# A transformer layer in one kernel: each side of all heads in a tile of its own, row tiles filled eight partitions apart, and a new order of the work

## The chip, the cores and the metric

The kernel runs on one core of a Trainium2 chip. The metric is the device time of one execution in microseconds. Before the change the median of three runs is 259.22 us (259.1 to 260.18).

## The reference

One pre-norm layer over x of 8 x 256 x 256 (batch, position, channel), with 16 heads of 16 channels:

```python
qkv = layernorm(x) @ w_qkv + b_qkv          # per head: q, k, v of 16 channels
cos, sin = sin_cach, cos_cach               # (swapped, as given)
q = q * cos + rotate_half(q) * sin          # rotate_half: (-second half, first half)
k = k * cos + rotate_half(k) * sin
logits = where(causal, q @ k.T / 4, -9e15)
x = x + softmax(logits) @ v @ w_o + b_o
w_t = clip(round(weight / (mean|weight| + 1e-10)), -1, 1) * mean|weight|
x = x + layernorm(x) @ w_t.T + bias
```

## The kernel before

The kernel handles the eight batches one after another, but with several in flight, and the order of the work on each engine is written out by hand: five long lists of calls, one for each engine (SP for transfers, GpSimd, ScalarE, VectorE, TensorE). Every engine works through its list in order and waits on semaphores, so a call that waits holds up all that stand behind it. Letters name a batch's stage; a call such as `maxima(4, 2)` is step 2 of batch 4.

For each batch z the stages are these. Statistics (VectorE), deviation (GpSimd, L377 to L387) and normalisation (ScalarE, L566) give xn, which TensorE transposes. The transposed xn is split into a high part in fp32r (`xn_high`, ScalarE) and the rest (`xn_low`, VectorE, L865), and `qk_project(z, s)` (L1092) multiplies them with the split weights, three matmuls for one product, into two PSUM banks. Before the change bank and first index are r, the parity of the head: a bank holds q and k (index w) of eight heads, with the two sides of the rotation in partitions 0 to 63 and 64 to 127.

`rope_products(z, r)` (L804) reads a bank: `rope_c` (L814) is the product with one table, 128 partitions and 256 columns for each w; `rope_s` (L817) is the product with the other table, and as it has to land on the other side, each half of the partitions is an instruction of its own, 64 x 256, with the sign in the table. `rope_sum(z, engine, r)` (L251, L255) adds the two, always on GpSimd. `high_parts(z, r)` (L546, L550) rounds the result to fp32r on ScalarE, and `low_parts(z, engine, r)` (L257, L261) takes the rest on VectorE, q and k as two instructions of 128 x 256. The tile `parts` has four slots of 256 columns for each r: 0 and 3 the high parts of q and k, 1 the low part of k, 2 that of q. There is one such tile; `high_parts` of the next batch waits until all transfers of the batch before have landed.

The scores need q and k with the head's channels on the partitions. So SP moves the parts into a row tile `qk_rows` (one of three slots), in three transfers of 256 KB for each r (`move`, L276 to L280): 16 groups of eight partitions of `parts` become 16 partitions of the row tile, each 16 KB long. The three products that make up q times k (high with high, high with low, low with high) are the three row sets, three partitions apart within the 48 rows of a half of 64 partitions:

```python
HIGH = slice(0, 4, 3)
MOVED = (HIGH, slice(0, 2), slice(2, 4))
qk_rows[z % SLOTS][ROWS * r + part:ROWS * r + PROD:GROUPS]   # <- parts[:, r, MOVED[part], :]
```

Below them stand five constant rows for each half: three that mask strips of 64 keys, and two that take the split row maxima, negated, which `move_maxima` (L292 to L298) brings in. The constant rows are loaded once (`spare`), converted to fp32r on GpSimd (L426) and copied into all three slots by `load_rows` (L268), 80 KB each. `scores(a, m)` (L1121) waits for all six transfers of its batch (`rows_in`), puts the diagonal mask down (L1137) and multiplies rows (L1143, 51 rows of contraction); VectorE's `maxima` (L831, L836) reads the banks; `split_maxima`, a transpose on TensorE (L1149), a copy on ScalarE (`max_t_copy`) and `move_maxima` bring the maxima into the rows; `scores_t` (L1157, L1168, 53 rows) computes the transposed scores with the maxima subtracted, `exps` (ScalarE, L558) their exponentials, `causal` (GpSimd, L395) the triangle, `values` (L1173, L1192) the product with v. Then come the division (`normalise_attention`), the output projection (`attn_project`), the residual, the second norm, the ternary layer (`ternary_linear`) and the store by SP. `v_project`, the maxima transpose and `qk_project(z, 0)` share one PSUM bank (`a1_ps`), as the arguments behind their batch numbers say, which are further waits. The ternary weights are made once by VectorE (`ternary_sum`, `ternary_weights`, L773 to L798).

## Time and profile before

| | before |
|---|---|
| median of three runs | 259.22 us |
| the profiled execution | 257.38 us |
| its span, first to last instruction | 255.3 us |
| TensorE matmul busy | 197.3 us |
| VectorE busy | 173.6 us |
| ScalarE busy | 108.6 us |
| GpSimd busy | 111.9 us |
| mean granted TensorE clock | 0.872 of full |
| moved by transfers | 19.88 MB in 15638 packets |

The profile is one execution, taken by the hardware profiler; its rows are in the last section before the prediction. PE is TensorE's matmul, PEld its weight load, DVE is VectorE, ACT ScalarE, POOL GpSimd, SP the engine that issues transfers (SPq its queue). A row of a group gives its line, engine, operation, output and inputs, shape and count, then busy time and the mean of one, then the idle time of the engine just ahead of it and what ended that. A window gives its length and, for each engine, busy time with the number of instructions, then the granted clock (1.00 is the upper level), the mean busy share of the 16 DMA engines (above 1 where more than one packet is in flight) and what they moved.

### The profile page before, as it was taken

The numbers are of one execution on the slowest core, as the hardware profiler recorded it, in microseconds if no ns is written. First come the engines' busy times: TensorE is split into PE (matmuls) and PEld (weight loads), VectorE is DVE, ScalarE is ACT, GpSimd is POOL, SyncE is SP. The second block draws the span as 40 slices with busy tenths as digits, with TensorE's granted clock in tenths as the row PEclk, the third lists the DMA queues.
The fourth block names the chain that finished last, engine by engine and source line by source line (L and its number), as shares of the span: only waits on it lengthen the run. The fifth ranks groups of instructions, "written<-read, shape, count | busy, mean of one in ns | idle before, by whom it ended". The sixth has DMA issues, their size and how long they took to land.

```text
span 255.3 us, 4850 instructions
## 1 busy us (share of the span) xinstructions
PE 197.3 (77%) x1850; PEld 151.6 (59%) x1850; DVE 173.6 (68%) x381; ACT 108.6 (43%) x204; POOL 111.9 (44%) x203
## 2 busy tenths in 40 slices
PE   5093836865988849999895989639889999996964
PEld 1062734744855538768664887429667786773732
DVE  0669648799798996999996469925987676130321
ACT  3233104025164253687147414623457475855110
POOL 1464042222654054569436107721567574938040
PEclk9779785597795985999999689956999999998899
DMA  6952968904917800493176011950198101010001
GB/s 242 310 152 63 133 73 124 123 2 103 131 24 143 108 4 1 87 130 39 46 158 91 3 41 47 141 69 0 43 153 103 47 3 47 2 44 0 12 29 41
DMA packets 15638, 19.88 MB, mean 78 GB/s; under 512 B 1512, under 2 KB 10856, under 8 KB 15616
## 3 DMA queue, kind: packets, MB, share of 16 engines
q1 hardware_dynamic: 15328, 18.80, 42.0%
q10 hardware_dynamic: 288, 0.79, 0.8%
q8 instruction: 14, 0.23, 0.4%
q14 instruction: 8, 0.07, 0.1%
HBM read 4.15 MB, written 2.10 MB: 24 GB/s over the span
## 4 chain that ended last, share of the span: by engine, by line
PE 32%; DVE 29%; DMA 17%; issue 8%; POOL 5%; ACT 4%; SPq 3%; POOLq 0%; DVEq 0%; ACTq 0%
DMA qk_rows<-parts 14%; DVE rope_s L817 9%; DVE neg_max L836 9%; PE a_ps L1105 6%; PE c_ps L1211 5%; DVE rope_c L814 4%; DVE parts L261 4%; PE score_ps L1143 4%; PE pv_ps L1192 4%; PE scoret_ps L1168 3%; PE score_ps L1137 3%; SPq L279 2%; ACT probs L558 2%; DMA v_bias<-in_b_v 2%; POOL probs L395 2%
## 5 line engine op out<-in xcount | busy, mean ns | idle before, releaser
L836 DVE TENSOR_REDUCE neg_max<-score_ps 128x2 f32<-128x512 f32 (+1 forms) x96 | 61.6, 683 | 21.5 <-PE score_ps L1143 20.9
L558 ACT ACTIVATE probs<-scoret_ps 128x512 f32<-128x512 f32 x96 | 52.2, 598 | 32.9 <-PE scoret_ps L1168 32.8
L395 POOL TENSOR_SCALAR_AFFINE_SELECT probs<-probs 128x256 f32<-128x256 f32 (+1 forms) x96 | 45.8, 499 | 39.6 <-ACT probs L558 38.4
L255 POOL TENSOR_TENSOR roped<-rope_c,rope_s 128x512 f32<-128x512 f32 x16 | 20.6, 1288 | 42.0 <-DVE rope_s L817 42.0
L1137 PE MATMUL score_ps<-tri_bf,ident_bf 64*128 64x128 bf16 (+1 forms) x96 | 17.7, 268 | 23.7 <-DVE neg_max L836 12.5
L817 DVE SCALAR_TENSOR_TENSOR rope_s<-a_ps,qk_bias,const 64x256 f32<-64x256 f32 x64 | 31.0, 484 | 0.9
L1143 PE MATMUL score_ps<-qk_rows 51*128 51x128 f32 (+1 forms) x256 | 30.3, 343 | 0.0
L1168 PE MATMUL scoret_ps<-qk_rows 53*128 53x256 f32 (+1 forms) x256 | 27.3, 313 | 3.9 <-ACT probs L558 2.6
L1192 PE MATMUL pv_ps<-probs,v 128*32 128x128 f32 (+1 forms) x512 | 26.6, 348 | 2.7 <-POOL probs L395 2.7
L550 ACT CAST parts<-roped 128x512 fp32r<-128x512 f32 x16 | 9.9, 619 | 43.1 <-POOL roped L255 31.4
L1168 PEld LDWEIGHTS scoret_ps<-qk_rows 53*128 53x128 f32 x256 | 19.0, 196 | 11.7 <-ACT probs L558 5.2
L1137 PEld LDWEIGHTS score_ps<-tri_bf,ident_bf 64*128 64x128 bf16 x96 | 5.8, 99 | 32.3 <-DVE neg_max L836 15.4
L1105 PE MATMUL a_ps<-xn_h,wqk_h 128*128 128x256 f32 x64 | 22.8, 357 | 2.0 <-DVE xn_l L865 2.0
L1143 PEld LDWEIGHTS score_ps<-qk_rows 51*128 51x128 f32 x256 | 22.5, 231 | 0.5
L1192 PEld LDWEIGHTS pv_ps<-probs,v 128*32 128x32 f32 x512 | 14.7, 113 | 11.7 <-POOL probs L395 3.5
L1105 PE MATMUL a_ps<-xn_h,wqk_l 128*128 128x256 f32 x64 | 20.9, 327 | 0.0
L1105 PE MATMUL a_ps<-xn_l,wqk_h 128*128 128x256 f32 x64 | 20.8, 325 | 0.0
L814 DVE SCALAR_TENSOR_TENSOR rope_c<-a_ps,qk_bias,const 128x256 f32<-128x256 f32 x32 | 15.4, 483 | 7.6 <-PE a_ps L1105 7.1
L412 POOL TENSOR_TENSOR x_bias<-x,linear_bias 128x512 f32<-128x512 f32 x8 | 10.2, 1280 | 21.6 <-DVE x L874 21.6
L261 DVE TENSOR_TENSOR parts<-roped,parts 128x256 fp32r<-128x256 f32 x32 | 15.9, 544 | 3.5 <-ACT parts L550 3.4
L1105 PEld LDWEIGHTS a_ps<-xn_h,wqk_h 128*128 128x128 f32 x64 | 15.3, 239 | 4.4 <-issue 3.9
L1211 PE MATMUL c_ps<-wf_t,xn_t 128*128 128x256 f32 x64 | 17.5, 420 | 0.2 <-ACT xn_t L592 0.2
(89 smaller groups left out, 355.6 us busy)
## 6 DMA issues: line engine op xcount, KB each, us to landing
qk_rows<-parts SPq DMA_DIRECT2D x48, 256.0 KB, 6.7
xs<-in_x SPq DMA_DIRECT2D x8, 256.0 KB, 5.8
out_y<-xs SPq DMA_DIRECT2D x8, 256.0 KB, 2.2
wqkv<-in_w_qkv ACTq DMA_DIRECT2D x2, 384.0 KB, 3.9
qk_rows<-spare_r SPq DMA_DIRECT2D x6, 80.0 KB
const<-in_consts SPq DMA_DIRECT2D x1, 256.0 KB, 4.5
wo<-in_w_o SPq DMA_DIRECT2D x1, 256.0 KB, 4.9
wf<-in_w_f SPq DMA_DIRECT2D x1, 256.0 KB, 5.2
```

The costliest lines, as they stand in the source:

```text
L261: last = eng.tensor_tensor(parts[:, r, slot, :], roped[:, r, w], parts[:, r, 3 * w, :].bitcast(F32), ALU.subtract)
L395: nc.gpsimd.affine_select(out=blk, in_=blk, compare_op=ALU.is_ge, fill=0.0, base=0, pattern=[[0, blk.shape[1]], [1, P]], channel_multiplie ...
L558: nc.scalar.activation(probs[n // 6][:, n % 6, :], scoret_ps[n % 2][:], ACT.Exp, scale=HD ** -0.5).then_inc(exp_done, 1)
L814: nc.vector.scalar_tensor_tensor(rope_c[:, r, w], src, bias, cos, ALU.add, ALU.mult)
L817: last = nc.vector.scalar_tensor_tensor(rope_s[to, r, w], src[of], bias[of], sin[of], ALU.add, ALU.mult)
L836: nc.vector.tensor_reduce(neg_max[a % 2][:, t, r, pairs.start:pairs.stop], score_ps[r][:].rearrange("p (h k) -> p h k", k=keys), AX.X, ALU ...
L1105: last = mm(dst, wpart[:, c, cols], xpart[:, c, :], start=c == 0 and xpart is xn_h and wpart is wqk_h, stop=c == C - 1 and xpart is xn_l)
L1137: mm(diagonal, (ident_bf if i == r else swap_bf)[rows, :], tri_bf[rows, 0:len(pairs), :], start=i == 0, stop=False, skip_group_check=True)
L1143: last = mm(dst[:, i * keys:(i + 1) * keys], rows[:, 0, t * P:(t + 1) * P], rows[:, 1, 0:keys], start=False, stop=u == pairs[-1], skip_gro ...
L1168: last = mm(dst[:, i * width:(i + 1) * width], rows[:, 1, t * P:(t + 1) * P], rows[:, 0, t * P:S], start=True, stop=True)
L1192: last = mm(pv_ps[VW * i:VW * (i + 1), base + t * P:base + S], v[c % SLOTS][:, t, 4 * g + i, :], src, start=t == 0, stop=t == 1)
L1211: last = mm(c_ps[:, cols], src_t[:, c, t * P:(t + 1) * P], w[:, c, :], start=c == 0, stop=c == C - 1)
```

## The change

The columns of w_qkv are ordered anew on the host, so that a bank and the first index of the tiles are the side s of the rotation (0 the first halves of all 16 heads, 1 the second), and the partitions hold parity, channel and head pair. The product with the other table now stays on its partitions and changes only the tile, so that `rope_s` is one instruction of 128 x 256 for each w; the sign moves from the table into the sum, which subtracts for side 0 and adds for side 1. A sum needs the products of both sides. The low parts of q and k stand in neighbouring slots (1 and 2) and are one instruction of 128 x 512. The three transfers of a side take slots 0 and 3, 0 and 2, 1 and 3, and write 16 partitions that are eight apart over all 128, beginning at rows 0, 4, 1 for side 0 and 5, 2, 3 for side 1. Partitions 6 and 7 of every eight hold the constant rows, so these are two transfers of 16 partitions, 256 KB each, for each slot, their load is 512 KB, and the rows of contraction become 62 and 64. The constants are converted on ScalarE (`spare_copy`).

All five lists have a new order. `rope_sum(0, 1)` goes to VectorE, all other sums stay on GpSimd. Both `rope_products` of a batch mostly stand next to each other. `add_value_bias`, `ternary_sum` and `ternary_weights` move on VectorE to the beginning, behind batch 0's and batch 1's products (they stood at maxima 1.1 and 2.1 to 2.3), and `value_bias` and `ternary_scale` on TensorE likewise. `v_project(3)` moves behind the maxima transpose of batch 1, `v_project(7)` ahead by about a batch. On SP, `load_rows(0)` comes second, and some stores and `move_maxima` change places.

```diff
+APART = 8
+SPARE = 6
+MAXROW = ROWS - 2
...
-        spare = sb("spare", [(ROWS_IN - BELOW) * PAIRS, 2 * S])
+        spare = sb("spare", [P, APART - SPARE, 2 * S])
...
-        HIGH = slice(0, 4, 3)
-        LOW_Q, LOW_K = 2, 1
-        MOVED = (HIGH, slice(0, 2), slice(2, 4))
+        HIGH, LOW = slice(0, 4, 3), slice(1, 3)
+        MOVED = (HIGH, slice(0, 3, 2), slice(1, 4, 2))
+        FIRST_ROW = ((0, 4, 1), (5, 2, 3))
+        def rope_sum(z, eng, s):
+            wait(eng, rope_mul, 2 * z + 2)
+            wait(eng, low_made[s], z)
+            eng.tensor_tensor(roped[:, s], rope_c[:, s], rope_s[:, s], ALU.add if s else ALU.subtract).then_inc(rope_made[s], 1)
+        def low_parts(z, eng, s):
+            wait(eng, high_made, 2 * z + s + 1)
+            eng.tensor_tensor(parts[:, s, LOW, :], roped[:, s], parts[:, s, HIGH, :].bitcast(F32),
+                              ALU.subtract).then_inc(low_made[s], 1)
...
-                for r in range(2):
-                    sp.dma_start(qk_rows[i][ROWS * r + BELOW:ROWS * r + ROWS_IN].bitcast(F32),
-                                 spare_r[:].bitcast(F32)).then_inc(const_rows_in[i], 16)
+                for j in range(APART - SPARE):
+                    sp.dma_start(qk_rows[i][SPARE + j::APART].bitcast(F32),
+                                 spare_r[:, j].bitcast(F32)).then_inc(const_rows_in[i], 16)
...
-                sp.dma_start(qk_rows[z % SLOTS][ROWS * r + part:ROWS * r + PROD:GROUPS].bitcast(F32),
-                             parts[:, r, MOVED[part], :].bitcast(F32)).then_inc(rows_in[z % SLOTS], 16)
+                sp.dma_start(qk_rows[z % SLOTS][FIRST_ROW[s][part]::APART].bitcast(F32),
+                             parts[:, s, MOVED[part], :].bitcast(F32)).then_inc(rows_in[z % SLOTS], 16)
...
             sp.wait_ge(spare_made, 1)
             load_rows(1)
+            load_rows(0)
             load_rows(2)
-            load_rows(0)
             move_high(0, 0)
+            move_high(0, 1)
             move_low(0, 0)
-            move_high(0, 1)
             move_low(0, 1)
...
-            pool.wait_ge(spare_in, 16)
-            nc.gpsimd.tensor_copy(spare_r[:], spare[:]).then_inc(spare_made, 1)
...
+            def spare_copy():
+                act.wait_ge(spare_in, 16)
+                nc.scalar.copy(spare_r[:], spare[:]).then_inc(spare_made, 1)
...
-            def rope_products(z, r):
+            def rope_products(z, s):
+                wait(dve, qk_ps, 2 * z + s + 1)
+                if s == 0:
+                    wait(dve, rope_made[0], z)
+                    wait(dve, rope_made[1], z)
...
                 for w in range(2):
...
-                    for side in range(2):
-                        of, to = (slice(ROWS * i, ROWS * (i + 1)) for i in (side, 1 - side))
-                        last = nc.vector.scalar_tensor_tensor(rope_s[to, r, w], src[of], bias[of], sin[of], ALU.add, ALU.mult)
+                    last = nc.vector.scalar_tensor_tensor(rope_s[:, 1 - s, w], src, bias, sin, ALU.add, ALU.mult)
...
             rope_products(0, 0)
             rope_products(0, 1)
+            rope_sum(0, dve, 1)
+            add_value_bias()
+            ternary_sum()
+            xn_low(1)
             low_parts(0, dve, 0)
-            xn_low(1)
             low_parts(0, dve, 1)
             rope_products(1, 0)
             rope_products(1, 1)
+            first_statistics(3)
+            ternary_weights()
+            xn_low(2)
+            maxima(0, 0)
+            low_parts(1, dve, 1)
             low_parts(1, dve, 0)
...
             scores(2, 2)
-            maxima_transpose(1, v_made, 4)
-            ternary_scale()
-            o_transpose(0, xnl_made, 5)
+            v_project(3, maxt_made, 2)
             scores(2, 3)
```

The middle of VectorE's list shows how a batch's steps stand to each other, before and after:

```diff
             rope_products(5, 0)
+            rope_products(5, 1)
             maxima(4, 0)
-            rope_products(5, 1)
+            output(0)
             maxima(4, 1)
+            low_parts(5, dve, 1)
             low_parts(5, dve, 0)
-            output(0)
+            residual(1)
             maxima(4, 2)
-            low_parts(5, dve, 1)
-            residual(1)
+            second_statistics(1)
             maxima(4, 3)
```

## Rows read from the trace of the kernel before

**Rows 1.** The page, parts 1 and 2: busy time of each engine; DMA packets by size.

```profile
PE 197.3 (77%) x1850; PEld 151.6 (59%) x1850; DVE 173.6 (68%) x381; ACT 108.6 (43%) x204; POOL 111.9 (44%) x203
...
DMA packets 15638, 19.88 MB, mean 78 GB/s; under 512 B 1512, under 2 KB 10856, under 8 KB 15616
```

**Rows 2.** Windows by stage: length, busy us (instructions) by engine, clock, DMA share, GB/s.

```profile
57.00:79.50 22.50, 17.10 (x165) 13.90 (x166) 20.64 (x44) 10.78 (x20) 12.00 (x20) 0.80 0.54 86
79.50:101.80 22.30, 17.73 (x161) 13.38 (x161) 18.75 (x44) 8.73 (x17) 6.32 (x14) 0.74 0.41 60
101.80:121.90 20.10, 19.17 (x228) 15.25 (x226) 19.39 (x43) 14.29 (x28) 14.17 (x28) 1.00 0.62 82
172.50:199.10 26.60, 24.03 (x241) 18.99 (x242) 20.06 (x44) 14.50 (x28) 13.99 (x24) 0.93 0.49 72
199.10:232.00 32.90, 31.33 (x358) 23.43 (x358) 16.80 (x39) 21.11 (x41) 20.56 (x40) 1.00 0.08 27
```

**Rows 3.** The page, part 4: the chain that ended last, share of the span by line.

```profile
DMA qk_rows<-parts 14%; DVE rope_s L817 9%; DVE neg_max L836 9%; PE a_ps L1105 6%; PE c_ps L1211 5%; DVE rope_c L814 4%; DVE parts L261 4%; PE score_ps L1143 4%; PE pv_ps L1192 4%; PE scoret_ps L1168 3%; PE score_ps L1137 3%; SPq L279 2%; ACT probs L558 2%; DMA v_bias<-in_b_v 2%; POOL probs L395 2%
```

**Rows 4.** The chain in order of time: start us, us, what.

```profile
27.92 9.79 DMA qk_rows<-parts
...
118.91 0.48 DVE rope_c L814
...
131.47 8.83 DMA qk_rows<-parts
...
163.12 7.93 DMA qk_rows<-parts
...
188.60 9.61 DMA qk_rows<-parts
```

**Rows 5.** Groups by line: name, shapes, count, busy us, mean ns, idle before and releaser.

```profile
L817 DVE SCALAR_TENSOR_TENSOR rope_s<-a_ps,qk_bias,const 64x256 f32<-64x256 f32 x64 | 31.0, 484 | 0.9
...
L255 POOL TENSOR_TENSOR roped<-rope_c,rope_s 128x512 f32<-128x512 f32 x16 | 20.6, 1288 | 42.0 <-DVE rope_s L817 42.0
...
L261 DVE TENSOR_TENSOR parts<-roped,parts 128x256 fp32r<-128x256 f32 x32 | 15.9, 544 | 3.5 <-ACT parts L550 3.4
...
L550 ACT CAST parts<-roped 128x512 fp32r<-128x512 f32 x16 | 9.9, 619 | 43.1 <-POOL roped L255 31.4 <-DMA qk_rows<-parts 11.7
...
L865 DVE TENSOR_TENSOR xn_l<-a_ps,xn_h 128x512 fp32r<-128x512 f32 x8 | 5.5, 685 | 1.9 <-ACT xn_h L564 1.9
```

**Rows 6.** Windows around single transfers, start and waits (columns as in rows 2).

```profile
4.30:13.00 8.70, 0.66 (x2) 0.00 (x0) 4.28 (x17) 2.57 (x5) 2.73 (x5) 0.77 1.02 321
13.50:22.80 9.30, 7.01 (x44) 5.32 (x42) 7.37 (x17) 2.64 (x5) 5.40 (x12) 0.88 0.36 90
23.78:25.13 1.35, 0.42 (x4) 0.18 (x2) 1.35 (x2) 0.68 (x2) 1.22 (x1) 1.00 0.79 194
64.00:71.00 7.00, 6.91 (x70) 6.06 (x68) 5.51 (x14) 2.03 (x4) 4.47 (x10) 0.79 1.07 131
138.00:140.30 2.30, 0.00 (x0) 0.00 (x0) 0.84 (x3) 0.95 (x2) 0.82 (x2) 1.00 0.14 18
140.30:149.50 9.20, 9.16 (x56) 7.88 (x57) 3.55 (x7) 2.64 (x5) 0.82 (x2) 0.63 0.01 3
167.50:171.10 3.60, 0.00 (x2) 0.01 (x2) 0.25 (x1) 1.30 (x3) 0.82 (x2) 0.50 0.51 64
171.00:180.00 9.00, 8.90 (x56) 7.99 (x57) 4.67 (x11) 2.26 (x4) 0.95 (x3) 0.71 0.00 0
```

**Rows 7.** The page, part 6: issues of the constant rows.

```profile
qk_rows<-spare_r SPq DMA_DIRECT2D x6, 80.0 KB
```

**Rows 8.** Windows, VectorE alone, over the ternary weights.

```profile
85.90:89.52 3.62, 3.45 (x10) 1.00 0.72 82
```

**Rows 9.** Tile view of qk_rows: L1168, duration ns min/median/max.

```profile
L1168 PE MATMUL scoret_ps<-qk_rows x256: 222/277/581, 61.6 to 230.6; 53*128 53x256 f32 x64, 53*128 53x128 f32 x64
```

**Rows 10.** Timeline near 16 us: one matmul of L1105.

```profile
16.04 0.28 PE L1105 MATMUL a_ps<-xn_l,wqk_h 128*128 128x256 f32 x1
```

More of the change, by code:

```diff
@@ L666, in _ @@
             o_copy(2, 1)
+            second_normalise(1)
             exps(3, 1)
-            second_normalise(1)
+            xn_high(6)
+            v_copy(5)
             exps(3, 2)
@@ L1258, in _ @@
+            scores(1, 2)
             scores_t(0, 0)
-            scores(1, 2)
-            qk_project(3, 0, maxt_made, 1)
+            qk_project(3, 1, xnl_made, 4)
+            scores_t(0, 1)
             scores(1, 3)
-            scores_t(0, 1)
-            qk_project(3, 1, xnl_made, 4)
             scores_t(0, 2)
+            xn_transpose(4, rope_mul, 8)
             scores(1, 4)
-            values(0, 0)
             scores_t(0, 3)
-            v_project(3, rope_mul, 7)
             scores_t(0, 4)
@@ L1282, in _ @@
             scores(2, 3)
-            qk_project(4, 0, maxt_made, 2)
             scores_t(1, 0)
-            ternary_transpose()
+            scores(2, 4)
             scores_t(1, 1)
-            scores(2, 4)
+            qk_project(4, 0, v_made, 4)
+            qk_project(4, 1, xnl_made, 5)
             scores_t(1, 2)
+            scores(2, 5)
             scores_t(1, 3)
-            scores(2, 5)
-            qk_project(4, 1, attn_made, 1)
-            attn_transpose(0)
-            maxima_transpose(2, rope_mul, 9)
+            o_transpose(0, rope_mul, 10)
@@ L1294, in _ @@
             scores(3, 0)
             scores_t(1, 4)
-            v_project(4, maxt_made, 3)
+            xn_transpose(5, attn_made, 1)
+            maxima_transpose(2, rope_mul, 9)
+            attn_transpose(0)
             scores_t(1, 5)
             scores(3, 1)
+            attn_project(0)
+            scores(3, 2)
+            scores_t(2, 0)
             values(1, 0)
             values(1, 1)
-            xn_transpose(5, rope_mul, 10)
-            scores(3, 2)
-            scores_t(2, 0)
@@ L1304, in _ @@
-            attn_project(0)
             scores(3, 3)
-            scores_t(2, 1)
             values(1, 2)
             values(1, 3)
+            scores(3, 4)
+            scores_t(2, 1)
+            v_project(4, maxt_made, 3)
+            scores(3, 5)
             scores_t(2, 2)
-            scores(3, 4)
+            xn2_transpose(0)
             o_transpose(1, xnl_made, 6)
+            qk_project(5, 0, v_made, 5)
+            qk_project(5, 1, attn_made, 3)
+            ternary_linear(0)
+            maxima_transpose(3, rope_mul, 11)
@@ L1312, in _ @@
+            scores(4, 0)
             scores_t(2, 3)
-            scores(3, 5)
-            xn2_transpose(0)
+            attn_transpose(1)
+            xn_transpose(6, rope_mul, 12)
+            scores(4, 1)
             scores_t(2, 4)
-            qk_project(5, 0, v_made, 5)
-            attn_transpose(1)
+            attn_project(1)
+            scores(4, 2)
             scores_t(2, 5)
-            scores(4, 0)
-            qk_project(5, 1, attn_made, 3)
-            maxima_transpose(3, rope_mul, 11)
@@ L1347, in _ @@
+            xn_transpose(7, rope_mul, 14)
+            scores(5, 1)
+            scores_t(3, 4)
+            attn_project(2)
             scores(5, 2)
-            scores_t(3, 4)
-            maxima_transpose(4, rope_mul, 13)
-            attn_project(2)
             scores_t(3, 5)
-            scores(5, 3)
-            v_project(6, maxt_made, 5)
-            xn_transpose(7, rope_mul, 14)
             values(3, 0)
             values(3, 1)
+            scores(5, 3)
             scores_t(4, 0)
-            scores(5, 4)
@@ L1410, in _ @@
             scores_t(6, 2)
-            ternary_linear(4)
+            xn2_transpose(4)
             attn_transpose(5)
@@ L1462, in constants @@
     table[:, C_COS:C_SIN] = for_x[:, channel].T
-    table[:, C_SIN:C_END] = for_rotated[:, channel].T * np.where(np.arange(P) < ROWS, 1, -1).astype(np.float32)[:, None]
+    table[:, C_SIN:C_END] = for_rotated[:, channel].T
     return table
```

435 lines of the change are left out of this document (205 added, 230 removed).

## The prediction

> **What bounds the kernel now.** I began with the busy time of the engines: TensorE is at work 197.3 us of the span of 255.3, VectorE 173.6 [rows 1], so no engine is a bound throughout. The windows by stage show where each one is. From 101.8 to 121.9 us, with the clock at its upper level, TensorE is busy 19.17 and VectorE 19.39 of 20.1 us: both are full, and a batch can hardly take less than about 20 us there. From 57.0 to 79.5 us VectorE has 20.64 of 22.5 and TensorE 17.10, at a clock of 0.80: VectorE sets the pace. From 199.1 to 232.0 us TensorE has 31.33 of 32.9 and VectorE half: the tail is TensorE's, and little in this change touches it [rows 2]. The chain of waits, by line, then names what lies between: 14% of the span in the transfers of the parts into the row tiles, 9% in rope_s (L817), 9% in the maxima [rows 3]. In order of time it shows the last transfer of a batch taking 9.79, 8.83, 7.93 and 9.61 us from issue to landing for batches 0, 5, 6 and 7 [rows 4], and the windows show what waits for it: TensorE does nothing from 138.0 to 140.3 and from 167.5 to 171.1 us, and in the stretches behind these gaps the granted clock is 0.63 and 0.71, so partly at the lower of its two levels, 1.2 GHz [rows 6].
>
> **The change, part by part.** *Products.* With a side of all heads in a tile of its own, rope_s takes the whole 128 partitions in one instruction. A batch had four rope_c and eight rope_s of 484 ns whatever their height [rows 5]; it now has four and four. That is 4 x 0.484 = 1.94 us less a batch, 15.5 us of VectorE over eight. Where it counts: batches 2 and 3, whose products run in and just ahead of the stage where VectorE sets the pace, 2 x 1.94 = 3.9 us. Batch 4's lie mostly in the next stage, where VectorE has 18.75 of 22.3 us [rows 2]: half, 1.0 us. From 101.8 us TensorE's 19.17 of 20.1 leave 0.9 us.
>
> *Sums.* Both sums now wait for all products of the batch, where the first used to run beside the second half. On GpSimd they take 1.29 us each [rows 5], one after the other, so the path from the last product to the last part grows by 1.29. Batch 0's second sum goes to VectorE (685 ns for another 128x512 subtraction, L865) [rows 5], where it runs beside GpSimd's.
>
> *Low parts.* Two halves of 544 ns become one of some 685 [rows 5]. The 544 is a mean over undisturbed and disturbed ones, so I bound the gain at nothing and 16 x (1.09 - 0.69) = 6.4 us, all of it beside other work in half of the batches, and take nothing: the nearest row is the undisturbed kind.
>
> *Transfers.* Their number, 48 of 256 KB, stays. Two things change. A source piece of the low transfers was two neighbouring slots, 2 KB; now every transfer has two pieces of 1 KB. Of 15638 packets [rows 1] 32 x 128 = 4096 become 8192. And the 16 rows lie eight apart over all 128 partitions, not three apart in one half. For what that costs, the trace has two prices. A high transfer, already in 1 KB pieces, that runs alone takes 1.35 us at 194 GB/s; four low ones behind each other run at 131 GB/s, 262 KB / 131 = 2.0 us each [rows 6]. So a lone transfer in small pieces is the faster one, and what slows the others is company. Bounds for the new kind: 1.35 and 2.0 us. I take 1.35, because the two transfers that follow one another no longer aim at neighbouring rows of one half. The four last transfers of a batch then end 4 x 0.65 = 2.6 us sooner.
>
> The trace does not show which rows collide, only that company costs half as much again. The Trainium skill, SBUF — State Buffer, section Door 1: The DMA port swizzle, says that the half of 64 partitions reaches eight of 16 ports, and by its table 16 rows eight apart reach eight ports too, four in each half. By that alone a transfer would gain nothing, and the term would be zero; no run here shows the ports. What that would make of the time is the first rival.
>
> *What this does to the waits.* After the last product, the path to the scores of a batch changes by -1.94 (products) + 1.29 (sums) - 2.6 (transfers) = -3.25 us. The gap at 138.0 goes whole, 2.3 us; of the one at 167.5 (3.6 us), 3.25; for batch 7, where TensorE has 24.03 of 26.6 us anyway [rows 2], I take 1.0 of the 2.57 left. Behind the two gaps the matmuls ran at 0.63 and 0.71 of the clock: 9.16 x 0.37 + 8.90 x 0.29 = 6.0 us would come back if it stayed up [rows 6]. Other gaps may bring it down; between 0 and 6.0 I take a quarter, 1.5.
>
> *Start.* The constant rows grow from 80 to 512 KB in the load and from six times 80 KB [rows 7] to six times 256 KB in the row tiles; all of it is on SP's queue ahead of batch 0's parts. Before, 837 KB moved from 13.5 to 22.8 us (90 GB/s), of which 491 were the constant rows; the remaining 346 and the 442 added, at the 321 GB/s of the loads, end at about 16.0 us [rows 6]. Six times 1.35 or 2.0 us brings the rows to 24.1 or 28.0. Before, batch 0's first transfer began at 23.78 [rows 6] and its last landed at 27.92 + 9.79 = 37.71 [rows 4], 13.9 us of which six transfers at 2.0 are 12.0, so 1.9 for landing. New: 24.1 + 8.1 + 1.9 = 34.1, or 28.0 + 12.0 + 1.9 = 41.9, against 37.7: between 3.6 less and 4.2 more. I take 0, near the middle. The conversion of these rows moves from GpSimd to ScalarE, behind xn_high(0), twice 619 ns [rows 5]; the first normalisation of batch 1 behind it isn't wanted before the products of batch 0 end.
>
> *Order.* The ternary weights (3.45 us of VectorE from 85.9 us [rows 8]) and the sum ahead of them go to the start, beside batch 0's last transfer, which alone holds the chain from 27.92 to 37.71 us [rows 4]; TensorE did not wait for them where they were, so they count nothing beyond the 1.0 above. The sum and the bias addition stand ahead of xn_low(1), some 1.1 us if batch 1's projection were late; it runs beside that same transfer. On GpSimd add_bias(0), one more 1.29 [rows 5], stands ahead of batch 1's sums and waits for the bias, with batch 1's projection as its cover. The value projections of batches 3 and 7 move in TensorE's list, stores and maxima in SP's: store(2) now stands ahead of the maxima of batch 5, and who waits for it is the transposed scores of 5. A matmul's rows of contraction rise from 51 to 62 and from 53 to 64; 53 rows and 256 or 128 columns have a median of 277 ns [rows 9], 128 rows and 256 columns 0.28 us [rows 10]: nothing, where more rows would cost nothing less than a wait of the list.
>
> **Sum.** 3.9 + 1.0 + 0.9 + 2.3 + 3.25 + 1.0 + 1.5 + 0 = 13.85, say 13.8 us. The profiled execution took 257.38 us, the median of the three runs is 1.84 above it: 257.4 - 13.8 = 243.6, and 245.4 against the median.
>
> **Rivals.** *The transfers get no faster.* For it: the small pieces, and a price that I have only from lone transfers; against it, small pieces alone are no slower. Then 2.6 us of each path go: the gaps give 0.65 each and not 2.3 and 3.25, no clock comes back, nothing for batch 7, a loss of 1.65 + 2.6 + 1.5 + 1.0 = 6.75, and the start costs 4.2: 245.4 + 10.95 = 256.4. Still faster, by 1.1%.
>
> *The new order makes TensorE wait (slower).* All lists are in order: TensorE's v_project(z), maxima_transpose and qk_project(z+1, 0) share a bank and each waits for a copy by ScalarE, which itself stands behind exponentials. One such stop has a price in the trace: 3.6 us without work and 2.6 of low clock after it, 6.2 us [rows 6]. From 13.8 / 6.2, the third stop in six batches, it is slower; with four, 245.4 + 24.8 = 270.2. For it: the projections moved, and maxima now follow products in one block. Against: VectorE's and TensorE's loads are as even as before, and paths became shorter.
>
> *What was removed was not on the path.* VectorE's and the transfers' gain falls into TensorE's own work, as from 101.8 us on [rows 2]; then about 258.5. Against it: TensorE does have gaps.
>
> **How the numbers follow.** A measurement of this kernel tells about 0.5% from no change, 1.3 us. Forecast 0.62, transfers no faster 0.15, new stops 0.14, not on the path 0.09. Faster: 0.62 less 0.02 for its edge, and 0.15: 0.75. Same: 0.02 + 0.09 = 0.11. Slower: 0.14. The range: below, the start at -3.6, the whole clock (+4.5) and batch 7's other 1.6 give 245.4 - 9.7 = 235.7, so 235; above it takes in the first rival and most of the third, 259. Left out are the stops and the edges.
>
> **What would show it.** rope_s with 32 instructions and 15.5 us; transfers with a median to landing of 4 to 5 us and a burst rate near 190 GB/s; scores of batch 0 at 34 to 42 us; no idle TensorE over 1 us ahead of the scores of batches 5 and 6, and a clock above 0.9 from 140 to 180 us. The forecast is wrong if the burst stays near 131 GB/s, if TensorE's idle before other lines than L1137 grows, or if the stage from 57 to 102 us keeps its 45 us.

## The result and the profile after

The changed kernel takes **224.37 us** (median of four runs, 222.06 to 225.18) where the kernel before takes 259.16: 0.8656 of it, 95% interval 0.8565 to 0.8746. A ratio in this document leaves out runs more than 1.5% above the fastest of the same kernel and a median does not, so the two can differ by about a per cent. The forecast was 245.4 us with a range from 235 to 259, so the direction holds and the size does not: 34.8 us came instead of 13.8. The profiled execution took 225.18 us with a span of 222.1, 33.2 us less than the span before.

The page of the changed kernel, parts 1, 2, 3 and 4, answers to [rows 1] and [rows 3]:

```profile
PE 185.0 (83%) x1850; PEld 143.9 (65%) x1850; DVE 153.2 (69%) x334; ACT 109.1 (49%) x205; POOL 113.0 (51%) x201
...
PEclk9999985985788969999999999999999999999997
...
DMA packets 20422, 21.41 MB, mean 96 GB/s; under 512 B 1584, under 2 KB 19120, under 8 KB 20400
...
PE c_ps L1212 12%; PE a_ps L1106 9%; PE pv_ps L1193 6%; PE scoret_ps L1169 5%; PE score_ps L1144 4%; DMA qk_rows<-parts 4%; POOL probs L393 3%; PE score_ps L1138 3%; DVE neg_max L836 3%; SPq L277 3%; POOL roped L256 2%; ACT probs L557 2%; ACT xn L567 2%; POOL x_bias L403 2%; PE a_ps L1203 2%
```

The same 1850 matmuls keep TensorE busy for 185.0 us instead of 197.3. That is 12.3 of the 33.2 us, by a higher clock (a mean of 0.939 against 0.872); the other 20.9 are idle time of TensorE that is gone (58.0 before, 37.1 now). The transfers into the row tiles fall from 14% of the chain to 4%, rope_s from 9% to under the 2% of the last entry, the maxima from 9% to 3%. TensorE's own lines now lead the chain.

The windows of the changed kernel, one stage after another, then one batch's six transfers (columns as in [rows 2]):

```profile
57.00:79.50 22.50, 18.75 (x218) 14.08 (x217) 19.91 (x42) 13.09 (x25) 12.55 (x25) 0.88 0.31 74
...
100.00:120.00 20.00, 19.80 (x236) 16.48 (x236) 16.42 (x35) 13.04 (x27) 12.94 (x22) 1.00 0.34 76
120.00:140.00 20.00, 19.83 (x234) 16.44 (x233) 16.77 (x36) 12.53 (x25) 13.27 (x22) 1.00 0.49 102
140.00:160.00 20.00, 19.01 (x215) 15.09 (x215) 17.87 (x38) 12.06 (x24) 12.46 (x21) 1.00 0.47 98
160.00:180.00 20.00, 19.81 (x226) 15.45 (x227) 14.47 (x31) 12.92 (x26) 11.40 (x23) 1.00 0.12 28
...
134.18:142.55 8.37, 8.11 (x107) 6.87 (x105) 6.40 (x15) 6.97 (x13) 6.44 (x13) 1.00 0.96 190
```

From 100 to 180 us TensorE is busy 78.45 of 80 at the upper clock level. Before, only the stretch from 101.8 to 121.9 us looked like that ahead of the tail; the gaps at 138.0 and 167.5 us with low clock behind them [rows 6] have no counterpart. Six transfers take 8.37 us at 190 GB/s, where company held them to 131 GB/s [rows 6].

When the first score matmul of each batch starts, in us from the start of the span:

| batch | 0 | 1 | 2 | 3 | 4 | 5 | 6 | 7 | end |
|---|---|---|---|---|---|---|---|---|---|
| before | 37.8 | 56.1 | 77.6 | 100.9 | 119.6 | 140.3 | 171.1 | 198.3 | 255.3 |
| after | 33.1 | 49.3 | 68.1 | 86.1 | 107.1 | 125.3 | 146.8 | 164.9 | 222.1 |
| gained | 4.7 | 6.8 | 9.5 | 14.8 | 12.5 | 15.0 | 24.3 | 33.4 | 33.2 |

Behind the scores of batch 7 nothing changed (57.0 and 57.2 us). 18.4 us of the gain lie between the scores of batches 5 and 7 alone (30.8 + 27.2 us before, 21.5 + 18.1 after). The forecast gave 3.25 + 1.0 and the returned clock to these two stages. Of what TensorE waited for, lines of the kernel before (waiter, what it waited for: us in total, times, longest):

```profile
PE score_ps L1137 <- DVE neg_max L836: 12.5, 13, 1.8
PE score_ps L1137 <- DMA qk_rows<-parts: 11.1, 4, 4.0
...
PE a_ps L1117 <- DVE rope_s L817: 4.3, 3, 2.1
PE a_ps L1051 <- DVE rope_s L817: 3.4, 2, 1.9
```

The same view of the changed kernel:

```profile
PE score_ps L1138 <- DMA qk_rows<-parts: 6.9, 1, 6.9
PE score_ps L1138 <- DVE neg_max L836: 5.0, 6, 1.5
...
PE a_ps L1052 <- DVE rope_s L817: 0.7, 1, 0.7
...
PE a_ps L1118 <- DVE rope_s L817: 0.5, 2, 0.3
```

One wait for transfers is left, that of batch 0. Of 7.7 us of waits for rope_s 1.2 are left, and those (the value projection, L1117, and the transposes, L1051) are not scores at all: they are TensorE's list waiting for VectorE's products before it may write the same bank. The forecast had no term for them.

### The profile page after: what moved, and what is told of

Same layout as the page of the kernel before. It is cut to its first block, busy times and chain, and to the rows that moved or that the text cites. A ratio compares the mean times of both kernels' runs of the same rounds, so it can differ in the third digit from the quotient of the medians.

```text
span 222.1 us, 4794 instructions
## 1 busy us (share of the span) xinstructions
PE 185.0 (83%) x1850; PEld 143.9 (65%) x1850; DVE 153.2 (69%) x334; ACT 109.1 (49%) x205; POOL 113.0 (51%) x201
## 4 chain that ended last, share of the span: by engine, by line
PE 47%; POOL 13%; DVE 11%; issue 9%; ACT 8%; DMA 7%; SPq 3%; POOLq 0%; ACTq 0%
PE c_ps L1212 12%; PE a_ps L1106 9%; PE pv_ps L1193 6%; PE scoret_ps L1169 5%; PE score_ps L1144 4%; DMA qk_rows<-parts 4%; POOL probs L393 3%; PE score_ps L1138 3%; DVE neg_max L836 3%; SPq L277 3%; POOL roped L256 2%; ACT probs L557 2%; ACT xn L567 2%; POOL x_bias L403 2%; PE a_ps L1203 2%
## 5 line engine op out<-in xcount | busy, mean ns | idle before, releaser
L836 DVE TENSOR_REDUCE neg_max<-score_ps 128x2 f32<-128x512 f32 (+1 forms) x96 | 61.5, 682 | 15.2 <-PE score_ps L1144 15.2
L393 POOL TENSOR_SCALAR_AFFINE_SELECT probs<-probs 128x256 f32<-128x256 f32 (+1 forms) x96 | 47.6, 516 | 41.1 <-ACT probs L557 39.9
L256 POOL TENSOR_TENSOR roped<-rope_c,rope_s 128x512 f32<-128x512 f32 x15 | 19.4, 1307 | 33.7 <-DVE rope_s L817 33.7
L1169 PE MATMUL scoret_ps<-qk_rows 64*128 64x256 f32 (+1 forms) x256 | 25.4, 297 | 4.1 <-ACT probs L557 3.2
L1144 PE MATMUL score_ps<-qk_rows 62*128 62x128 f32 (+1 forms) x256 | 28.0, 321 | 0.0
L1169 PEld LDWEIGHTS scoret_ps<-qk_rows 64*128 64x128 f32 x256 | 18.5, 190 | 9.3 <-ACT probs L557 5.5
L1193 PEld LDWEIGHTS pv_ps<-probs,v 128*32 128x32 f32 x512 | 14.7, 111 | 12.7 <-POOL probs L393 4.7
L1144 PEld LDWEIGHTS score_ps<-qk_rows 62*128 62x128 f32 x256 | 20.4, 210 | 0.4
L1138 PE MATMUL score_ps<-tri_bf,swap_bf 64*128 64x128 bf16 (+1 forms) x96 | 16.4, 256 | 0.0
L1212 PE MATMUL c_ps<-wo,attn_t 128*128 128x256 f32 x64 | 15.9, 392 | 0.5 <-ACT attn_t L587 0.5
L817 DVE SCALAR_TENSOR_TENSOR rope_s<-a_ps,qk_bias,const 128x256 f32<-128x256 f32 x32 | 15.2, 475 | 0.0
L1106 PEld LDWEIGHTS a_ps<-xn_h,wqk_l 128*128 128x128 f32 x64 | 14.6, 229 | 0.0
```

Source lines behind the costliest of these rows:

```text
L256: eng.tensor_tensor(roped[:, s], rope_c[:, s], rope_s[:, s], ALU.add if s else ALU.subtract).then_inc(rope_made[s], 1)
L393: nc.gpsimd.affine_select(out=blk, in_=blk, compare_op=ALU.is_ge, fill=0.0, base=0, pattern=[[0, blk.shape[1]], [1, P]], channel_multiplie ...
L817: last = nc.vector.scalar_tensor_tensor(rope_s[:, 1 - s, w], src, bias, sin, ALU.add, ALU.mult)
L836: nc.vector.tensor_reduce(neg_max[a % 2][:, t, r, pairs.start:pairs.stop], score_ps[r][:].rearrange("p (h k) -> p h k", k=keys), AX.X, ALU ...
L1106: last = mm(dst, wpart[:, c, cols], xpart[:, c, :], start=c == 0 and xpart is xn_h and wpart is wqk_h, stop=c == C - 1 and xpart is xn_l)
L1138: mm(diagonal, (ident_bf if i == r else swap_bf)[rows, :], tri_bf[rows, 0:len(pairs), :], start=i == 0, stop=False, skip_group_check=True)
```

## The experiments

Three theories of the 21 us that the forecast lacks (245.4 - 224.4): **transfers** (faster than counted, at more places), **products** (four instructions fewer in a batch, on a path that was not followed), **order** (the five new lists). Each kernel is timed beside the kernel before on the same chip. In kernels that keep old lists with new tiles, or the reverse, the constant rows come as that layout needs them.

**The three parts, one at a time.** The first has the five new lists over the old tiles, products and transfers.

```diff
...
             move_low(3, 0)
-            move_low(3, 1)
             move_maxima(1)
+            move_low(3, 1)
             move_maxima(2)
...
```

> The kernel with the five new lists, but tiles by parity of the head, rope_s in halves of the partitions, low parts in two instructions, rows three apart in a half and 80 KB of constant rows, all as before (the constants are converted on ScalarE, as the new list has it). Theory A, the order and the faster stages each carry a part and only together keep TensorE full: 240 to 250 us, the burst of transfers near 131 GB/s, and TensorE still idle ahead of some scores. Theory B, the order carries it, because it starts the products of batch z+1 ahead of the scores of batch z: under 232 us. Theory C, the layout carries it (VectorE's 15.5 us and the transfers): above 252 us.

Measured: 257.63 us against 258.09, ratio 0.9956 (0.9913 to 0.9999). The order alone is worth about nothing, the case named for theory C. In its trace (a run of 260.14 us) this is a gain and a loss: 44 us between the scores of batches 5 and 7, where the kernel before took 58, and 99 between those of 1 and 5, where it took 84. Its clock line (part 2 of its page; a digit stands for 6.4 us) is low in that earlier stretch, and the window shows one batch's transfers at the old rate:

```profile
PEclk9998867955555597559985999999999999998897
```

```profile
142.65:154.66 12.01, 10.61 (x128) 9.13 (x124) 9.45 (x24) 7.25 (x14) 6.07 (x13) 1.00 0.98 132
```

The second has the new tiles, products and transfers under the old lists; one entry stands earlier, because a sum now needs the products of both sides.

```diff
...
+            rope_products(4, 1)
             low_parts(4, dve, 0)
             first_statistics(6)
             maxima(3, 0)
-            rope_products(4, 1)
             maxima(3, 1)
...
```

> The kernel with the new tiles, transfers and constant rows under the five old lists; one step is moved, rope_products(4,1) to ahead of low_parts(4,0), since a sum now waits for both sides. Theory A: 238 to 250 us, transfers near 190 GB/s and shorter waits ahead of the scores, but the products of batches 6 and 7 still begin several us after the scores of 5 and 6. Theory B: above 252 us. Theory C: under 232 us. The sum on record, which gave the layout's parts 13.8 us and the order nothing, says 245.

Measured: 245.6 us, ratio 0.9518 (0.9456 to 0.9579), in theory A's range. That is the sum on record, 245.4, to 0.2 us: as a number it was a sum for the new layout under the old order, though its terms are not what came (below). TensorE's waits in it, then two windows:

```profile
PE a_ps L1053 <- ACT xn L570: 9.6, 1, 9.6
PE scoret_ps L1170 <- ACT probs L560: 7.8, 6, 3.4
PE score_ps L1139 <- DVE neg_max L838: 7.3, 7, 2.3
...
PE score_ps L1139 <- DMA qk_rows<-parts: 3.2, 1, 3.2
...
PE a_ps L1119 <- DVE rope_s L819: 1.1, 2, 0.8
```

```profile
80.00:100.00 20.00, 12.76 (x102) 10.77 (x102) 14.71 (x36) 6.19 (x13) 5.78 (x12) 0.75 0.11 20
140.00:160.00 20.00, 15.23 (x183) 12.20 (x181) 14.98 (x29) 9.79 (x19) 11.90 (x18) 1.00 0.44 95
```

Here no engine is full: TensorE has 12.76 and 15.23 of 20 us and VectorE 14.7 and 15.0. TensorE's waits are spread over ScalarE, VectorE and the transfers, and only 1.1 us of them are for rope_s.

The third is the changed kernel with each rope_s as two instructions over 64 partitions, as before.

```diff
-    last = nc.vector.scalar_tensor_tensor(rope_s[:, 1 - s, w], src, bias, sin, ALU.add, ALU.mult)
+    for half in (slice(0, ROWS), slice(ROWS, P)):
+        last = nc.vector.scalar_tensor_tensor(rope_s[half, 1 - s, w], src[half], bias[half], sin[half], ALU.add, ALU.mult)
```

> The changed kernel, with rope_s again as two instructions of 64 partitions: 32 more instructions of some 480 ns, 15.4 us more of VectorE in all. If TensorE is the bound from batch 4 on, only batches 0 to 3 can show it: 3 to 8 us longer. Rival, VectorE's time is on the path all along: 12 to 15 us longer. Rival, VectorE has room everywhere: under 2 us.

Measured: 245.08 us, ratio 0.947 (0.9367 to 0.9572). 17.7 us more of VectorE's busy time (170.9 against 153.2) cost 20.7 us of time, more than any of the three expectations. Its waits and windows:

```profile
PE score_ps L1139 <- DVE neg_max L837: 9.3, 11, 1.6
PE a_ps L1053 <- DVE rope_s L818: 8.0, 6, 2.1
...
PE a_ps L1204 <- DVE rope_s L818: 2.1, 1, 2.1
...
PE a_ps L1119 <- DVE rope_s L818: 1.4, 3, 0.9
```

```profile
140.00:160.00 20.00, 18.31 (x216) 14.69 (x216) 17.70 (x36) 11.70 (x23) 11.98 (x18) 1.00 0.45 95
160.00:180.00 20.00, 17.30 (x201) 13.34 (x201) 18.30 (x39) 9.98 (x20) 11.66 (x19) 1.00 0.40 85
```

TensorE waits for rope_s for 8.0 + 2.1 + 1.4 = 11.5 us, against 0.7 + 0.5 = 1.2 in the changed kernel.

**What makes the transfers fast.** The changed kernel with the 16 rows of a transfer three apart in one half of the partitions, as before:

```diff
...
-    sp.dma_start(qk_rows[z % SLOTS][FIRST_ROW[s][part]::APART].bitcast(F32),
+    sp.dma_start(qk_rows[z % SLOTS][ROWS * s + part:ROWS * s + 48:3].bitcast(F32),
```

> The changed kernel, with the 16 rows of a transfer three apart within one half of 64 partitions and the constant rows below them, so the rows no longer hold what the products need and the output has other values; number, size and pieces of all transfers stay as they are. If the spacing is what made the transfers fast: bursts at 125 to 145 GB/s instead of 186 to 213, landing later by 3 to 4 us a batch, and 3 to 12 us longer. Rival, the pieces of 1 KB made them fast: bursts near 190 GB/s and the same time within 1.5 us.

Measured: 248.79 us against 258.09 (four runs, 244.19 to 251.71). The window of one batch's transfers, and TensorE's waits:

```profile
132.69:145.17 12.48, 10.70 (x128) 9.17 (x124) 10.05 (x26) 7.25 (x14) 6.48 (x14) 1.00 1.04 127
```

```profile
PE score_ps L1138 <- DMA qk_rows<-parts: 15.0, 4, 9.5
PE scoret_ps L1169 <- DMA qk_rows<-max_t: 8.0, 2, 4.6
```

The old rate is back, as expected, and with it some 20 to 27 us, where 3 to 12 were expected. Then the pieces, with the old 2 KB ones for the low rows:

```diff
-        MOVED = (HIGH, slice(0, 3, 2), slice(1, 4, 2))
+        MOVED = (HIGH, slice(0, 2), slice(2, 4))
...
```

> The changed kernel, with the low parts' slots exchanged so that two of three transfers have pieces of 2 KB again (this needs the low parts as two instructions of 128x256 for a side, two more of some 420 ns for one of 690). If the piece has no part in it: bursts within 10 GB/s of the 186 to 213 now, and 0 to 3 us longer for VectorE's sake. If the small pieces made the transfers fast: bursts below 160 GB/s and over 8 us longer.

Measured: 226.45 us, ratio 0.8802 (0.8742 to 0.8862), and a batch's transfers at 196 GB/s:

```profile
133.53:141.66 8.13, 7.61 (x101) 6.15 (x99) 6.41 (x15) 6.85 (x13) 6.08 (x13) 1.00 0.91 196
```

The size of the pieces plays no part in the rate; the low parts in two instructions, which this kernel needs, may account for the 2 us, which was not tried apart. Next, one half as before but four apart, so that spacing and half are told from each other:

```diff
...
-    sp.dma_start(qk_rows[z % SLOTS][FIRST_ROW[s][part]::APART].bitcast(F32),
+    sp.dma_start(qk_rows[z % SLOTS][ROWS * s + part:ROWS * (s + 1):4].bitcast(F32),
```

> The changed kernel, with the 16 rows of a transfer four apart within one half of 64 partitions and the constant rows in the fourth places, so the rows no longer hold what the products need and the output has other values. If it is evenness that counts (by the port table two rows for each of eight ports, as with eight apart): a batch's six transfers in 8 to 9 us, near 190 GB/s, and 224 to 228 us. If the half counts (three transfers that follow each other into one half): 11 to 13 us, near 130 GB/s, and 240 to 250 us.

Measured: 223.66 us, ratio 0.8583 (0.8511 to 0.8655).

```profile
130.73:139.16 8.43, 8.17 (x108) 6.93 (x105) 6.45 (x15) 6.97 (x13) 6.50 (x13) 1.00 0.99 189
```

Staying in one half costs nothing; three apart does. And the kernel before with this one change, rows four apart instead of three:

```diff
...
-    sp.dma_start(qk_rows[z % SLOTS][ROWS * r + part:ROWS * r + PROD:GROUPS].bitcast(F32),
+    sp.dma_start(qk_rows[z % SLOTS][ROWS * r + part:ROWS * (r + 1):4].bitcast(F32),
...
```

> The kernel before, old lists and all, with only the 16 rows of a transfer four apart in their half and the constant rows in the fourth places (so the rows no longer hold what the products need, and the output has other values). The transfers go at near 190 GB/s, four low ones ending 2.6 us sooner. By the sum on record this alone is worth 1.65 + 2.6 + 1.5 + 1.0 = 6.75 us at the gaps: 250 to 253 us. If fast transfers are worth little without VectorE's relief and the lead, as the order alone was: within 2 us of before. If they are worth by themselves what they are worth in the changed kernel (24 us): under 240 us.

Measured: 244.92 us against 258.67 (its four runs lie between 242.6 and 248.0): 13.7 us, where the sum on record gives this 6.75. A batch's six transfers, then one that runs alone:

```profile
126.04:133.63 7.59, 7.55 (x116) 5.62 (x114) 6.58 (x16) 4.28 (x9) 4.96 (x9) 1.00 0.86 209
25.25:26.60 1.35, 0.52 (x4) 0.28 (x3) 1.35 (x2) 0.59 (x1) 1.32 (x1) 1.00 0.79 194
```

In company the rate is 209 GB/s, where rows three apart had 131; alone it is 1.35 us at 194 GB/s, the same as three apart [rows 6]. So the spacing matters in company only. It gives as much under the old order as the whole new layout (245.6); the whole-side products, with sums that wait for both sides, add nothing to it there.

**Lead.** The changed kernel with the projections and products of batches 6 and 7 two steps later, behind more of the scores of 5 and 6:

```diff
...
-            rope_products(6, 0)
-            rope_products(6, 1)
             maxima(5, 0)
             output(1)
             maxima(5, 1)
-            low_parts(6, dve, 0)
+            rope_products(6, 0)
+            rope_products(6, 1)
             residual(2)
             maxima(5, 2)
+            low_parts(6, dve, 0)
...
```

> The changed kernel, with the query and key projections and the products of batches 6 and 7 again behind two steps of the scores of batches 5 and 6, as in the old order (ScalarE's and GpSimd's lists follow). If the lead of the products is what the new order gives: the scores of 6 and 7 begin 3 to 8 us later each, TensorE stops ahead of them, 6 to 14 us longer in all. Rival, the lead is not it and the transfers are now fast enough anyway: within 3 us.

Measured: 235.22 us, ratio 0.9086 (0.901 to 0.9162), 10.8 us over the changed kernel. Its windows show the old picture again in two places:

```profile
130.00:140.00 10.00, 8.32 (x48) 6.43 (x46) 4.09 (x10) 2.47 (x5) 3.96 (x5) 0.70 0.09 30
160.00:170.00 10.00, 7.13 (x102) 4.68 (x101) 4.79 (x12) 5.91 (x12) 8.91 (x14) 0.83 0.30 70
```

In the first, 48 matmuls in ten us, TensorE idle for a sixth of them, and the granted clock at 0.70; in the second TensorE is idle for 2.9 us. The scores of batch 6 follow those of 5 after 27.3 us and those of 7 after another 25.0 (21.5 and 18.1 in the changed kernel). In the changed kernel the products of batches 5, 6 and 7 begin 3.1, 1.7 and 4.5 us ahead of the scores of the batch before; in the kernel before 0.7 us ahead, then 9.5 and 5.7 us behind them; in this run 3.1 us ahead, then 5.4 and 5.4 us behind.

**VectorE's load or its place.** The halves of the third experiment, and maxima over 11 of 16 keys, which takes 16 us off VectorE at other places; only the maximum that is subtracted differs.

```diff
-    score_ps[r][:].rearrange("p (h k) -> p h k", k=keys),
+    score_ps[r][:].rearrange("p (h k) -> p h k", k=keys)[:, :, 0:keys * 11 // 16],
```

> The changed kernel with rope_s in halves again (15.4 us more of VectorE), and with the maxima reading only 11 of 16 keys (96 x 0.17 = 16 us less of VectorE), so the output has other values and VectorE's total is that of the changed kernel. If the 20.7 us that the halves cost come from VectorE's load, wherever it lies in the batch: 222 to 229 us. If they come from the place, the path from the projection over the products and sums to the transfers, which is 2 us longer in each batch: 234 us or more.

Measured: 238.08 us, ratio 0.9218 (0.9122 to 0.9315). Part 1 of its page, and its waits:

```profile
PE 187.6 (80%) x1849; PEld 145.4 (62%) x1850; DVE 156.4 (67%) x366; ACT 109.2 (47%) x205; POOL 112.4 (48%) x201
```

```profile
PE a_ps L1053 <- DVE rope_s L818: 7.3, 6, 1.7
PE score_ps L1139 <- DVE neg_max L837: 5.0, 9, 1.3
...
PE a_ps L1119 <- DVE rope_s L818: 2.2, 3, 1.0
...
PE a_ps L1204 <- DVE rope_s L818: 1.7, 1, 1.7
```

VectorE's load is within 3.2 us of the changed kernel's, and the wait for maxima is back at its 5.0 us; the kernel is still 13.7 us slower, with 7.3 + 2.2 + 1.7 = 11.2 us of waits for rope_s. So about 7 of the 20.7 us go with VectorE's load and about 14 with the place, an estimate, since shorter maxima also shorten a wait of TensorE for them (9.3 us with the halves alone).

**Clock.** The kernel before, with matmuls over zeros ahead of the scores of batches 0, 5 and 6, which keep TensorE at work while it waits:

```diff
+    wait(pe, max_done, FILLS * a)
+    for _ in range({0: 24, 5: 10, 6: 16}.get(a, 0)):
+        mm(score_ps[0][:], zeros_bf[:, 0:P], zeros_bf[:], start=True, stop=True)
```

> The kernel before, with matmuls of zeros in TensorE's gaps ahead of the scores of batch 0 (24), 5 (10) and 6 (16), and nothing else. If the clock behind the gaps is a cost of its own, as the 6.0 us of the sum on record have it for batches 5 and 6: clock near 1.00 from 140 to 180 us and 5 to 9 us shorter. Rival, what follows the gaps waits for others anyway: clock up, under 2 us shorter.

Measured: 254.54 us against 257.72, ratio 0.9789 (0.9708 to 0.987).

```profile
140.00:150.00 10.00, 10.00 (x82) 7.83 (x82) 6.02 (x14) 3.81 (x8) 1.85 (x5) 1.00 0.10 31
170.00:180.00 10.00, 10.00 (x106) 8.24 (x108) 7.26 (x16) 3.67 (x8) 2.09 (x3) 1.00 0.01 2
```

The clock stays up in both stages, where it was 0.66 and 0.69 in the same windows of the kernel before, and the kernel is 3.2 us faster by the medians, 5.4 by the ratio (3.4 to 7.5). In its trace 4.7 us of that lie between the scores of 5 and 7 (53.3 us for 58.0). The changed kernel has low stretches left, among them 33 to 40 and 50 to 60 us. It was first given 24 zero matmuls ahead of batch 0's scores alone:

```diff
+    wait(pe, max_done, FILLS * a)
+    for _ in range({0: 24}.get(a, 0)):
+        mm(score_ps[0][:], zeros_bf[:, 0:P], zeros_bf[:], start=True, stop=True)
```

> The changed kernel with 24 matmuls of zeros ahead of the wait for batch 0's rows, where TensorE has nothing to do for 6.9 us. If the low clock behind that gap costs time: the clock from 33 to 40 us at its upper level and 1 to 3 us shorter. Rival, VectorE sets the pace there: clock up, time the same within 1 us.

Measured: 222.47 us, ratio 0.852 (0.8442 to 0.8599), an interval that overlaps the changed kernel's: not to be told apart. Nor did the clock reach its upper level; the window from 33 to 40 us of the changed kernel, then of this one:

```profile
33.00:40.00 7.00, 6.83 (x50) 6.21 (x52) 4.04 (x7) 1.14 (x2) 0.00 (x0) 0.64 0.65 153
```

```profile
33.00:40.00 7.00, 6.41 (x54) 5.88 (x56) 4.24 (x8) 1.14 (x2) 0.00 (x0) 0.76 0.62 148
```

Then with 18 more, ahead of four steps of the scores of batches 0 and 1, and beside it the changed kernel itself once more:

```diff
...
+    for _ in range({(0, 4): 2, (0, 5): 6, (1, 0): 6, (1, 1): 4}.get((a, m), 0)):
+        mm(scoret_ps[0][:], zeros_bf[:, 0:P], zeros_bf[:], start=True, stop=True)
```

> The changed kernel with the 24 matmuls of zeros ahead of batch 0's rows, and 18 more (2, 6, 6, 4) ahead of the waits for the maxima at scores (0,4), (0,5), (1,0), (1,1), where TensorE stood idle for 0.5 to 1.5 us each, into a bank not yet in use. If the clock of 0.58 from 50 to 60 us, where TensorE is busy 9.0 of 10 us, costs time of its own: clock above 0.9 there and 2 to 4 us shorter than the changed kernel. Rival, VectorE sets the pace through batch 1 whatever the clock: within 1 us of it.

> The changed kernel as it is, beside the run above on the same chip: 222 to 226 us.

Measured: 218.57 us (217.98 to 220.69, six runs), ratio 0.8468 (0.8419 to 0.8516), against 223.3 us, ratio 0.8624 (0.8575 to 0.8672), for the changed kernel on the same chip. The same window of the one with zero matmuls, then of the changed kernel:

```profile
50.00:60.00 10.00, 8.95 (x90) 6.83 (x86) 9.20 (x18) 3.08 (x7) 1.83 (x3) 1.00 0.38 76
```

```profile
50.00:60.00 10.00, 8.97 (x67) 7.86 (x64) 7.25 (x14) 1.45 (x3) 0.82 (x2) 0.58 0.50 103
```

90 matmuls, four of them over zeros, instead of 67 in the same ten us, at a clock of 1.00 instead of 0.58 (0.63 in the run on the same chip). This version is faster than both kernels.

## Why the prediction was wrong

The experiments make a table of two orders, two kinds of products and two rates of transfers (medians, us):

| transfers, products | old order | new order |
|---|---|---|
| slow, halves | 258 | 257.6 |
| slow, whole sides | not run | 248.8 |
| fast, halves | 244.9 | 245.1 |
| fast, whole sides | 245.6 | 224 |

With fast transfers, the whole sides alone are worth nothing, the order alone is worth nothing, and both together 21 us. That is what a sum of parts, each priced in the kernel before, cannot show. Two things lie under the table. With whole sides a sum also waits for the products of both sides, which was not taken apart from them. And the order's nothing is again a gain and a loss: with fast transfers and halves the new lists take 43.7 us between the scores of 5 and 7 where the old ones take 49.1, but begin the scores of 5 at 142.0 us instead of 134.3. Whole sides turn that loss round: 125.3.

**The step that failed** is the one on the order. Its moves are priced at nothing (*they count nothing*, of the ternary weights and the sum ahead of them), and the new place of the products of batches 6 and 7 has no term at all; with it goes the price of the products, counted for batches 2 to 4 and little more (*From 101.8 us TensorE's 19.17 of 20.1 leave 0.9 us*). The one full stretch was taken for what all later stages are. It is what they can become: the stages of batches 5 and 6 had 30.8 and 27.2 us, of which the gap ahead of the scores of 6 (3.25), batch 7's 1.0 and the clock's 1.5 were counted as gain, 5.75 us, and 18.4 came. The new lists put the projection and products of batches 6 and 7 ahead of the scores of the batch before, so that sums, parts and transfers run beside a batch of scores and hardly any of it is waited for. That lead is worth 10.8 us, shown by taking it away. The other half lies earlier: against the new layout under the old order, the changed kernel's scores gain 9.4 us from batch 1 to 4, lose 1.4 to batch 5 and gain 10.1 from there to 7 (their starts in the two traces). What gives the earlier 9.4 us stays open. It is not the lead alone: the products of batch 4 begin 5.1 us ahead of the scores of 3, and under the old lists it was 9.3. The ternary weights, which left this part of VectorE's list, are one candidate, and no run moves them alone.

The order can do this only when the products are short. With this goes a wait that the prediction did not read. TensorE's list holds value projections and transposes that need the bank from which VectorE forms the products. In the kernel before they stood for 4.3 + 3.4 us; under the new order, with halves, for 11.5 us, with whole sides 1.2. Less load elsewhere on VectorE leaves most of it (11.2 us). So *products* was a term on TensorE's path and not only where VectorE is full. That these waits are the reason is argued and not shown: under the old order whole sides bring them down to 1.1 us too, and no time is gained by it. Why 11.5 us of waits come with 20.7 us of time is partly open; the clock goes with it (TensorE is busy 198.0 us in the kernel with halves, 185.0 in the changed one, for the same matmuls), and its page says so:

```profile
PE 198.0 (81%) x1849; PEld 153.1 (62%) x1850; DVE 170.9 (70%) x366; ACT 109.4 (45%) x205; POOL 113.6 (46%) x201
```

**Transfers.** The rate was right: 1.4 us for each (8.37 / 6, 1.35 taken) and a burst near 190 GB/s, with a median to landing of 4.7 us where 4 to 5 were named. The reason was not (*no longer aim at neighbouring rows of one half*): four apart in one half is as fast as eight apart over both, 189 and 190 GB/s. Under the old order fast transfers are worth 13.7 us, where the terms that hang on them (the two gaps, batch 7, the clock) come to 2.3 + 3.25 + 1.0 + 1.5 = 8.05, part of which was put to the products. That the sum was right for the old order is thus chance: its terms for transfers were too small, and the products' 3.9 + 1.0 + 0.9 are not seen there.

Beside the rival of no faster transfers, which is out, stood the count of ports. The Trainium skill, SBUF — State Buffer, section Door 1: The DMA port swizzle, gives which partitions share a port; counted row by row, three apart puts one to three of the 16 rows on a port of eight, four or eight apart exactly two. If the fullest port sets the time, that is an estimate of 3 / 2 = 1.5 between the kinds, and 189 / 127 = 1.49 was measured. So counted, the table agrees with the runs in company, and the count of ports alone, which the prediction used, does not. It does not agree with a transfer that runs alone: 1.35 us with rows three apart [rows 6] and with rows four apart. The fullest port is thus not the whole account, and why the spacing counts in company stays open. No run shows the ports themselves.

**Clock.** A quarter of the 6.0 us, 1.5, was taken; kept up in the kernel before, it goes with 4.7 us less between the scores of 5 and 7, so the term was too small. In the changed kernel the clock is 0.99 from 90 us on: the gaps did not move elsewhere but went.

**Start.** Taken at 0 between −3.6 and +4.2; it is −4.7, beyond the lower bound. One chain row of the changed kernel stands for [rows 4]'s first:

```profile
23.97 9.06 DMA qk_rows<-parts
```

It lands at 33.03 us, before at 37.71. Under the old lists the new layout has the first scores at 34.3 us, 3.5 ahead of the kernel before, so only the last 1.2 us are the new order's.

**Products, sums, low parts.** The groups of the changed kernel:

```profile
L256 POOL TENSOR_TENSOR roped<-rope_c,rope_s 128x512 f32<-128x512 f32 x15 | 19.4, 1307 | 33.7 <-DVE rope_s L817 33.7
...
L817 DVE SCALAR_TENSOR_TENSOR rope_s<-a_ps,qk_bias,const 128x256 f32<-128x256 f32 x32 | 15.2, 475 | 0.0
...
L261 DVE TENSOR_TENSOR parts<-roped,parts 128x512 fp32r<-128x512 f32 x16 | 13.9, 888 | 0.3 <-ACT parts L549 0.2
```

32 of rope_s with 15.2 us, as forecast; the low parts at 888 ns each and not 685, so 13.9 us of 15.9 remain. GpSimd's sums take 1.31 us each, near the 1.29 counted; whether the lead hides them was not tried. More rows of contraction in a matmul cost nothing that the profile shows. **The tail** is unchanged, as forecast. **The rival of new stops** (270.2) and **that of a gain off the path** (258.5) are both out: with whole sides and fast transfers the lists did not make TensorE wait, they were what let it run.

## What to carry to other kernels

Before pricing a new order as nothing, look for the stages that are longer than the fullest one and ask how long they would be if nothing waited; that difference, not the idle gaps ahead of one line, was near what order and shorter paths gave together (30.8 and 27.2 us against 20.1 are 17.8, and 18.4 came). Read the waits of the critical engine for every line, not for the line under change alone: a helper engine's product may hold back work that has nothing to do with it, through a bank. And when several transfers run together, compare their rate with that of one alone, and try another spacing of their rows first: in the kernel before, that one change was worth 13.7 us, in a run whose rows held other values than the products need.

## What the runs showed of the hardware

Transfers of the same 256 KB, on one queue, into 16 rows of a tile, a batch's six in company: 127 GB/s with the rows three apart, 189 with four apart in one half, 190 with eight apart over both, 196 with eight apart and the low rows read in pieces of 2 KB in place of 1 KB. Spacing alone is worth half as much again, in company; alone, a transfer three apart and one four apart ran at 194 GB/s both.

The whole-side subtraction of low parts takes 888 ns on the mean, the same shape elsewhere 685 [rows 5]. Its view (min/median/max):

```profile
L261 DVE TENSOR_TENSOR parts<-roped,parts x16: 674/751/1429, 20.6 to 153.1; 128x512 fp32r<-128x512 f32 x16
```

In the trace the six of the 16 with no GpSimd instruction beside them take 674 to 684 ns; of the ten with one, two take 682 and 693 and eight 809 to 1429. So the mean is high only where GpSimd works beside it; that it is the cause was not tried by a run.

The granted clock came back wholly with 42 zero matmuls in short waits, 0.58 (0.63 beside it) to 1.00 from 50 to 60 us, and the time fell by 4.7 us with them.
